# Another order in which each engine takes the stages of its two samples

### What is the reference?

```python
def reference(x, ...):
    x = x + L0_attn_a(_layernorm(x, axis=-1), ...)   # attention over heads, per token
    x = x + L0_ffn(_layernorm(x, axis=-1), ...)
    x = x + L0_attn_b(_layernorm(x, axis=-1), ...)   # recurrence
    x = x + L0_ffn(_layernorm(x, axis=-1), ...)
    x = x + L1_attn_a(_layernorm(x, axis=-1), ...)   # 16 heads
    x = x + L1_ffn(_layernorm(x, axis=-1), ...)
    x = x + L1_attn_b(_layernorm(x, axis=-1), ...)
    x = x + L1_ffn(_layernorm(x, axis=-1), ...)
    x = x + L2_attn_a(_layernorm(x, axis=-1), ...)   # causal, difference of two
    x = x + L2_ffn(_layernorm(x, axis=-1), ...)
    x = x + L2_attn_b(_layernorm(x, axis=-1), ...)   # rotary
    x = x + L2_ffn(_layernorm(x, axis=-1), ...)
    x = x + L3_attn_a(_layernorm(x, axis=-1), ...)   # convolution, scan, gated
    x = x + L3_ffn(_layernorm(x, axis=-1), ...)
    x = x + L3_attn_b(_layernorm(x, axis=-1), ...)   # retention
    x = x + L3_ffn(_layernorm(x, axis=-1), ...)
    return x
```

### What was edited?

Only the strings of TURNS for gpsimd, scalar, tensor and vector are others; the one for sync is the same. Each digit is the sample whose next stage the engine takes. All strings keep their length and their count of zeros and ones, and no program of a stage is touched. Some of the rows of the strings:

```diff
 TURNS = {
     "gpsimd":
-        "01001011000101010101010110100000000111111111000000000111111111001010000000001111"
-        "111111000000000111111111000111010011010011000101011100010101010110100111",
+        "01010100010101100101010110100000000111111111000000000111111111001010000000001111"
+        "111111000000000111111111000111010011010011000100111100010101010110100111",
     "scalar":
-        "00110011010001001000001000010101010011010001011000101010101111011011010101001010"
-        "00100101011101000010101011010010101011011101101111011010100111001010001000100000"
...
-        "110111011100100101100110101100101111",
+        "00110101010001010000001000010101010011010100011000101010101111011011010110100010"
+        "10000101011101000010011011100010101101011110101111011010100111001001001000100000"
...
+        "101101111100100101100110101100101111",
     "tensor":
-        "00110000001110001000100100010011010011010100010101000101010001101011101010101001"
...
-        "00010000100010001001010011110101101000011001001101111011011111111111111100110001"
...
-        "01000101000000000000110101011101010101000110101101100110111101011101101011110100"
+        "00110000001110010000100100010011010011001010010101000101010001011011101010101001"
...
+        "00010000001001010101110010001111010000100001001101111011011111111111111101011000"
...
+        "01001001000000000000101010111110010100011100011101010101111100111101101011101100"
         "101001100110101010110011010101101111",
     "vector":
-        "00011010010110001110101000100100110111010001010010101000000100111010110001101010"
-        "10100011110110101110011000000010110010100111010011001100111101101011101000100001"
...
-        "101111010111",
+        "00101010010011100110101001000010110110110001010010110100000000111010110001110010"
+        "10100011110110110011010100000010110100100111010101011000111101101011011000100001"
...
+        "101111011011",
     "sync":
         "0000111011000011101100001110110001011011",
 }
```

More of the change, by code:

```diff
@@ L93 @@
[L93 to L98, removed]
@@ L99 @@
-        "110111011100100101100110101100101111",
-    "tensor":
-        "00110000001110001000100100010011010011010100010101000101010001101011101010101001"
[L102 to L105, removed]
-        "00010000100010001001010011110101101000011001001101111011011111111111111100110001"
-        "10101010100000000011010110110101011001001110101001011011111010110101001010100100"
-        "00010001001000000001001000010101111101011001011100101011111011011111111111111100"
-        "10100001010000000000110101101100101010110011010101110111101101110110110010101110"
-        "01000101000000000000110101011101010101000110101101100110111101011101101011110100"
+        "00110101010001010000001000010101010011010100011000101010101111011011010110100010"
@@ new lines @@
+        "10000101011101000010011011100010101101011110101111011010100111001001001000100000"
+        "00100110010011110010101011011101101100101011010010100100010100110010100110111101"
+        "01010101110111011011100100101110000000011011001111100001000000010011010100010101"
+        "11011110111101111011001110001001001100101010001101001001100110101011001001101110"
+        "00010001110010101011000100101101001101111110111110100111001001010101001010000011"
+        "01100101001001110011010011010110010111000100000100011011001101101011101101111110"
@@ new lines @@
+        "10110110010010001010010100110100110001110000010101100000001101010111011111100111"
+        "101101111100100101100110101100101111",
+    "tensor":
+        "00110000001110010000100100010011010011001010010101000101010001011011101010101001"
+        "01010101011101000101011011010100100101110010010101010010101110101101110110101111"
+        "11010100100010000000100010001011001101011001010010110010101110101100100101011010"
+        "01011011010010010101011011010011011010110100101010101011101010110101111110000010"
+        "01100100100000000011001011000101101110101010110101110110110110110011000101010100"
+        "00010000001001010101110010001111010000100001001101111011011111111111111101011000"
+        "10101010010000000101100011110010101101010110110010110011110111010100101010100010"
+        "00010100010101011010101001001011010000000000010010111110111110111111111111111010"
+        "01100010010000000000110010110111001101001011110010101111011101110110110010101110"
+        "01001001000000000000101010111110010100011100011101010101111100111101101011101100"
@@ L111 @@
         "101001100110101010110011010101101111",
     "vector":
-        "00011010010110001110101000100100110111010001010010101000000100111010110001101010"
-        "10100011110110101110011000000010110010100111010011001100111101101011101000100001"
-        "00101001101100100101010101001001010100011010010011110101011011011101011110101001"
-        "00100001100100001100011011101110001111111011101011000010000100101000011011100111"
-        "01001001101001010111110011011001101011000101110001001101010011011101011010100100"
@@ new lines @@
+        "00101001011100100101010010101001010100011001100101010111101011011011011011011001"
+        "00100001101000100100011011011110010111111011101010100010000101010000101101010100"
+        "10011010001111010010111010110110110000001100110011010111110111011001110011000010"
+        "01011000100011010110100010010110011001000111011010011011100101001101011101010110"
+        "11011011011001100010010100110001101000101100011010011110000010111111010010101110"
+        "00100100100010011111101100101100101100110100010010100101001000111100111000111010"
@@ L123 @@
+        "00010101011011100001101110111010100110010101000101101011110001110101100111000110"
+        "101111011011",
     "sync":
```

### Where does the old version spend its time?

One profiled execution on the slowest core, in us unless ns is written; L12 is line 12 of the kernel. 1 busy time (PEld: TensorE's weight loads), 2 busy tenths in 40 slices (PEclk: granted clock), 3 DMA queues, 4 the chain that ended last, 5 costly groups with the idle time before them and its releaser, 6 DMA issues.

```text
span 1063.6 us, 11305 instructions; the slowest of 8 cores (1039.2 to 1063.6 us)
## 1 busy us (share of the span) xinstructions
PE 752.2 (71%) x4018; PEld 475.3 (45%) x4018; DVE 590.1 (55%) x1343; ACT 400.6 (38%) x895; POOL 251.9 (24%) x290
## 2 busy tenths in 40 slices
PE   2000589989855998997468986689868954586775
PEld 1000345655533465565224874258733433244564
DVE  5999556647679757723543235531363265535553
ACT  1000245645634465534145331453322421363442
POOL 5355453234014314402100011000110132002121
PEclk7555678989966698857668997599865575588897
DMA  8910000000000000000110011100111001200000
GB/s 208 300 62 0 0 1 1 1 1 1 1 1 1 1 1 1 1 0 16 16 31 2 1 18 13 31 1 1 23 23 17 2 12 18 31 2 0 1 1 10
DMA packets 18617, 22.63 MB, mean 21 GB/s; under 512 B 4608, under 2 KB 15488, under 8 KB 18304
## 3 DMA queue, kind: packets, MB, share of 16 engines
q1 hardware_dynamic: 18560, 21.90, 8.9%
HBM read 15.14 MB, written 0.26 MB: 14 GB/s over the span
## 4 chain that ended last, share of the span: by engine, by line
PE 48%; DVE 29%; ACT 5%; POOL 5%; SPq 4%; DMA 4%; issue 4%; POOLq 0%; DVEq 0%; ACTq 0%
PE psum L1254 5%; SPq L920 4%; PE psum L1728 4%; DMA arena<-arena 4%; PE psum L1710 4%; DVE inner L421 3%; PE psum L475 3%; PE psum L1020 3%; PE psum L1323 3%; PE psum L456 2%; DVE maxima L1115 2%; PE psum L1225 2%; PE psum L1044 2%; POOL rstd L411 2%; DVE arena L648 2%
## 5 line engine op out<-in xcount | busy, mean ns | idle before, releaser
L410 POOL TENSOR_SCALAR rstd<-mv 128x2 f32<-128x2 f32 (+3 forms) x56 | 12.5, 223 | 612.8 <-DVE mv L397 385.0
L1115 DVE TENSOR_REDUCE maxima<-psum 128x4 f32<-128x1024 f32 (+1 forms) x64 | 71.9, 1151 | 86.6 <-PE psum L996 86.5
L894 ACT ACTIVATE arena<-psum 128x512 f32<-128x512 f32 (+1 forms) x128 | 68.9, 570 | 75.6 <-PE psum L1044 75.2
L456 PE MATMUL psum<-ident,tok 128*128 128x128 f32 x52 | 14.1, 366 | 112.6 <-DVE tok L626 84.7
L1254 PE MATMUL psum<-arena 64*128 64x128 f32 (+1 forms) x256 | 66.3, 391 | 2.3 <-ACT arena L1379 1.8
L1710 PE MATMUL psum<-arena,L1f_w 128*128 128x256 f32 x256 | 67.7, 392 | 0.0
L1728 PE MATMUL psum<-arena,L1f_w 128*128 128x256 f32 x256 | 66.8, 388 | 0.0
L1750 ACT ACTIVATE arena<-psum 128x512 f32<-128x512 f32 x64 | 37.1, 596 | 75.0 <-PE psum L1728 75.0
L456 PEld LDWEIGHTS psum<-ident,tok 128*128 128x128 f32 x52 | 6.9, 174 | 123.4 <-DVE tok L626 85.9
L1393 ACT ACTIVATE arena<-psum,maxima 128x128 f32<-128x128 f32 (+1 forms) x128 | 49.1, 392 | 31.9 <-DVE maxima L1461 31.6
L456 PE MATMUL psum<-ident,inner 128*128 128x128 f32 x80 | 21.2, 356 | 55.7 <-DVE inner L421 52.4
(11 more groups left out here) (373 smaller groups left out, 1727.4 us busy)
## 6 DMA issues: line engine op xcount, KB each, us to landing
arena<-arena SPq DMA_DIRECT2D x96, 64.0 KB
L1f_w<-in_L1f_w SPq DMA_DIRECT2D x2, 2048.0 KB, 14.7
L0f_wqkv<-in_L0f_wqkv SPq DMA_DIRECT2D x2, 768.0 KB, 8.7
L3b_dec<-in_L3b_dec SPq DMA_DIRECT2D x1, 768.0 KB, 8.0
L0f_w<-in_L0f_w SPq DMA_DIRECT2D x2, 341.0 KB, 9.1
L0a_w<-in_L0a_w SPq DMA_DIRECT2D x2, 256.0 KB, 5.6
L0f_wo<-in_L0f_wo SPq DMA_DIRECT2D x2, 256.0 KB, 8.7
L2f_w<-in_L2f_w SPq DMA_DIRECT2D x2, 256.0 KB, 8.7
```

Source lines behind the costliest of these rows:

```text
L456: last = pe.transpose(psum[s][:, b * BANK + i * P:b * BANK + (i + 1) * P], src(s, i), w["ident"][:])
L894: act.activation(att_probs(s, pair)[:, hh, 0:seen], bank(s, hh, seen), ACT.Exp, scale=a.scale).then_inc(*sig("exp_done", s).up())
L1115: dve.tensor_reduce(maxima[s][:, at:at + 4].rearrange("p (i h) -> p h i", h=2), psum[s][:, first * BANK:(first + 2) * BANK].rearrange("p ( ...
```

### How fast was the old version?

| | before |
|---|---|
| median of 3 runs | 1069.44 us (1065.6 to 1071.73) |
| span of the profiled execution | 1063.6 us on the slowest core (1039.2 to 1063.6 over the cores) |
| TensorE matmuls (PE) | 752.2 us, 71% of the span, x4018 |
| TensorE weight loads (PEld) | 475.3 us, 45%, x4018 |
| VectorE (DVE) | 590.1 us, 55%, x1343 |
| ScalarE (ACT) | 400.6 us, 38%, x895 |
| GpSimd (POOL) | 251.9 us, 24%, x290 |
| instructions | 11305 |

### What was expected?

The prediction took no single engine to bound the kernel, only TensorE's 219 us of idle time to be open to change. It forecast 1069.4 - 6.5 = 1063 us, 8 times in 10 between 1037 and 1090 us.

### What happened to the run time?

Change in run time: +3.0%.

| | before | changed |
|---|---|---|
| median | 1067.52 us (4 runs) | 1103.2 us (4 runs, 1096.23 to 1114.93) |
| ratio changed to before | | 1.0298, 95% interval 1.0251 to 1.0346 |
| profiled execution | 1063.6 us span | 1097.96 us, span 1096.2 us |
| TensorE matmuls, slowest core | 752.2 us | 774.2 us |
| TensorE matmuls, median of die 1 (cores 4 to 7) | 743.7 us | 744.9 us |

The account below looks back on a forecast made before the run.

Parts of the forecast that it names:

- No engine bounds the kernel, and the change moves only what fills idle time: Whole kernel: TensorE is busy 752.2 of 1063.6 us; all work and waits stay, only idle time and granted clock can change.
- its 219 idle microseconds: From 100 us to the end, TensorE is busy 745 us of 964 and idles 219 us, spread over all stages.
- I credited the new order with 3% of the idle time, 6.5 us: From 100 us on, the new order was to win some 3% of TensorE's 219 us idle time, 6.5 us.
- The waits that hold the chain are within one sample and stay: VectorE's maxima before the next scores, attention's placing transfers (27.8 us of TensorE's idle time) and normalised rows: waits in any order.
- In the first 100 us at most 12.8 us can be won: First 100 us: VectorE alone is the limit, busy 87.19 us, so a new order wins at most the remaining 12.8 us.
- The tail is kept: End of the kernel: both orders end nearly alike, TensorE's last 36 digits unchanged, so no change was expected there.
- The strongest way to the other side, 1091 us: Engines wait in turn for a late stage, lowering the clock; 10% of idle time lost, 22 us; slower by over 0.5%: 0.34.
- 1069.4: The whole kernel's starting time in us, from which the forecast subtracted its 6.5 us gain.

### Why was the prediction wrong?

**The main cause.** In the new order VectorE takes two stages of sample 1 ahead of a normalising stage of sample 0, in the second layer of the first local attention. One of the two waits 2.21 us for TensorE, so TensorE waits up to 1.70 us for sample 0, and its clock then stays at half for 20 to 34 us on all eight cores, while it is busy throughout. With the three digits of VectorE's string that do this put back, the kernel was 0.8% slower than before and no longer 3.0% (ratio 1.0081 against 1.0298), and the half-clock stretch was gone on all eight cores. With the digits kept and the wait filled with six useless transposes it was 0.6% slower, with the stretch on one core of eight. The cores of die 1, which had no other disturbance in the profiled executions, took 1059.2 us before, 1072.8 with the change, 1059.8 with the digits back and 1059.6 with the filled wait (medians).

**Why it is the clock.** A wait of 1.70 us can't cost 20 us as a wait. On one core, 25 us at half clock held 96 matmuls where 25 us at full clock had held 159. In the first local attention, on die 1, TensorE's busy time grew from 136.7 to 152.0 us and its idle time from 16.1 to 19.5.

**What stays open.** The wait does not bring the half clock everywhere. A pause of 1.6 to 1.7 us put into the old order at the same place brought it on one core of eight; VectorE's three digits alone in the old order, with waits up to 0.92 us, on two; these digits with the swap on TensorE that makes VectorE wait on four; the new order up to the end of the first local attention on eight. The clock records of these kernels hold a pattern. On 26 profiled cores of four kernels (the changed one, its early part alone, the pause, the two swaps) the wait was 1.6 us or more. On all of them the stage ahead also begins behind a wait, of 1.34 or 1.35 us, and the clock falls behind that for 3.4 or 6.8 us. Where that first fall began 1.95 to 2.19 us after the stage ahead, 12 cores, all had the long stretch, of 30.7 us; where it began after 2.22 to 2.63 us, 11 cores, none had; the other three (1.20 and twice 2.83 us) had one of 23.9 us, which begins some 6 us behind the wait. So the place of the wait in the clock's own course goes with the outcome, under the old order and the new alike. No run sets that place, so it is a pattern and not a shown cause; and some cores had the stretch with waits under 1 us. It is open, too, whether the new order brings the clock of 0.81 on die 0, which makes the rest of the 3%: no core had it in the profiled executions with the digits put back or with the wait filled.

**Step by step.**

- *No engine bounds the kernel, and the change moves only what fills idle time.* Half right. No instruction of work was added, and VectorE's busy time stayed (590.1 and 591.4 us). But I took TensorE's 752 us as fixed and looked for the gain or loss in its 219 idle microseconds. On die 1 TensorE's busy time moved by 15 us up in the first local attention and by 17 us down in the second, with the half-clock stretches; it is the same in sum by luck (743.7 and 744.9 us; with VectorE's three digits put back it was 728.2).
- *I credited the new order with 3% of the idle time, 6.5 us.* This is the step that failed. No row carried it, and its sign was wrong: the idle time grew, from 219 to 229 us on the slowest core and from 222.7 to 235.9 us in the median of die 1, where that is as much as the kernel lost. Some 10 of these 13 us lie in sublayers 6 to 11, three in the first local attention. The local reading that would have helped is which stage each swapped digit moves, and whether that stage had slack. Before the change sample 0's normalising stage was done at 242.26 us on one core, and TensorE came to it at 245.75; two stages of sample 1, with a wait of 2.21 us in between, were moved into these 3.5 us.
- *The waits that hold the chain are within one sample and stay.* Wrong where it mattered: the costly wait is between the samples, sample 0's stage behind sample 1's on one engine. The waits that I named hardly changed (27.8 and 26.0 us for TensorE on the placing transfers); the one for VectorE's maxima stands in neither of the two rows that I gave for it.
- *In the first 100 us at most 12.8 us can be won.* As a bound it held; VectorE is busy 86.48 us of 100 there and was 87.19. The first sublayer lost 2.2 us for sample 0.
- *The tail is kept.* Right within 2 us: from the end of sample 0's eleventh sublayer to the end of the span it takes 121.3 us and took 123.0.
- *The strongest way to the other side, 1091 us.* This is what happened, engine after engine waiting in turn and a lower clock behind it. I gave it too little weight, and sized it by idle time and not by the clock: the profiled execution took 1098 us and the median was 1103.2, outside my range up to 1090. What took it so far is die 0, 17.5 us longer than die 1 in the profiled execution and with the clock at 0.81 for part of it, for which I had no term; the 13.6 us of die 1 alone would have given some 1083 us (an estimate, 1069.4 + 13.6).

**The rest of the loss.** From the first experts to the rotary attention every kernel with the new order there took 379 to 386 us in the median of its cores (378.0 on die 1 of the changed one), and every one with the old order 368 to 370; 8 to 18 us, with little difference in half-clock time. It is idle time of TensorE: 93 to 95 us there with the new order, 81 to 83 with the old. With the new order only behind the first local attention it lies in the three attentions (82.1, 93.2 and 84.5 us, before 77.6, 89.9 and 81.4); the experts between them take the same. I have not traced it to a swap. It is paid for by the recurrence and the second local attention, 192 us in place of up to 211, so that this part of the new order alone comes out even (ratio 1.0002).

### What carries over to other kernels?

Judge a reordering by its swaps, not by the sum: for each stage that is put behind another sample's, read from the trace how long before its use it was ready, and what the stage now ahead of it waits for. Where TensorE is nearly full, look at what follows a short wait in the granted clock before calling the wait small. When such a wait can't be ordered away, useless matmuls in it can cost less than the wait.

### What did the runs show of the hardware that I had not expected?

TensorE at half clock did not come back while it was busy: 25.00 us of 25.00 at 0.50, after a wait of 1.70 us. A stretch of 38 us at half clock stood in the second local attention of the kernel before, on six cores of eight. Over all profiled executions it stood on 17 of 40 cores with the old order in that part and on none of 40 with the new; what decides among the former is not shown, as two cores that began the part at 272.1 and 272.2 us differ in it. The Trainium skill, in "TensorE: Matmul & The Clock Gate", Part 1, says that the default state is throttled and that activity releases the throttle. The trace agrees that the fall follows a wait; that activity releases the throttle did not hold here for the 20 to 34 us of the stretch, and the measurement decides.

In the changed kernel the 0.81 level stood on all four cores of one die and on none of the other. It came in the profiled executions of three of the ten kernels here. In the other two it came in pairs of cores: with the pause in the old order from 441 us on cores 6 and 7 and from 1022 us on cores 4 and 5, and with two of TensorE's digits put back on all eight cores, from 137, 956, 304 and 981 us on the four pairs in turn. The Trainium skill, in "TensorE: Matmul & The Clock Gate", under "Seeing it yourself", tells of a limiter that takes a whole die to 13/16 of the clock when several of its cores run dense matmuls. The 0.81 on die 0 of the changed kernel agrees; the pairs, which begin at different times on one die, do not, and the measurement decides.

The cores' times are spread even without a change: of the kernel before, the cores of one execution ran from 1039.2 us (core 1, without the stretch of 38 us) to 1063.6 (core 0, with it). The metric is the slowest of eight such draws.
